# A two-layer retention kernel: work of three engines reordered around the second norm and the masked keys

## The diff under test

The second norm's statistics are taken one pair of tiles after the other, where they had been interleaved. On DVE the second normalise and the sum of the states go ahead of the bias of the last product, the queries and the first masked copy of the keys; DVE makes two of the masked copies where it made three, and ACT two. PE projects the values before the keys. The tanh reads the biased copy of its input from SBUF where it read PSUM with a bias of its own, and runs on ACT after the score copies of tile 1, where it ran ahead of the GELUs; the multiply that uses it (`gates`) runs on DVE after the masks of tile 1, where it ran ahead of those of tile 0.

```diff
@@ PE
-                        pe.wait_ge(tanh_ok, r.count(1, 1))
+                        pe.wait_ge(proj_out, r.count(2, 2))
...
+                    project(r, 2)
                     project(r, 1)
-                    project(r, 2)
@@ ACT
-                act.wait_ge(projected, r.count(OUTS, n + 1))
+                act.wait_ge(projected, r.count(OUTS, V_DONE if n == 2 else XO_DONE))
+                if n == 3 and r.past():
+                    act.wait_ge(gate_ok, r.count(1, 0))
...
-                    nc.scalar.activation(th[:, :, :], by_tile(R[OUTS - 1]), ACT.Tanh, scale=0.5,
-                                         bias=hbias[:, ly:ly + 1]).then_inc(tanh_ok, 1)
+                    act.wait_ge(proj_out, r.count(2, 2))
+                    nc.scalar.activation(th[:, :, :], xo_in[:, :, :], ACT.Tanh, scale=0.5).then_inc(tanh_ok, 1)
...
                 if has_r:
                     keys_by_token()
-                    tanh()
+                    keys(2)
...
                     copy_scores(1, 1)
+                    tanh()
                     spread_values()
@@ DVE
-                    add_retention(0)
-                    dve.wait_ge(res1, f.count(2, 1))
-                    sums(X[fst], st2, 0).then_inc(ln2, 1)
-                    add_retention(1)
...
+                    for h in range(TILES // PAIR):
+                        pair = slice(h * PAIR, (h + 1) * PAIR)
+                        add_retention(h)
+                        dve.wait_ge(res1, f.count(2, h + 1))
+                        sums(X[fst], st2, h).then_inc(ln2, 1)
+                        dve.wait_ge(ln2, f.count(6, 3 * h + 1))
+                        mean_and_variance(mv2, st2, h).then_inc(ln2, 1)
+                        dve.wait_ge(ln2, f.count(6, 3 * h + 2))
+                        shifted(vv2[:, pair], mv2[:, pair, :]).then_inc(ln2, 1)
...
                 if has_r:
                     decayed_keys()
+                if has_f:
+                    second_normalise()
+                if has_r and has_f:
+                    whole_sums()
+                if tail is not None:
+                    last_bias()
+                if has_r:
+                    decayed_queries()
                     keys(0)
                 if has_f:
-                    second_normalise()
-                if has_r:
-                    decayed_queries()
-                if tail is not None:
-                    last_bias()
-                if has_r and has_f:
-                    whole_sums()
+                    low_part(f, z2_l, F2, z2_h, z2_hok, z2_lok)
                 if has_r:
                     keys(1)
-                if has_f:
-                    low_part(f, z2_l, F2, z2_h, z2_hok, z2_lok)
-                if has_r:
-                    keys(2)
-                    gates()
...
                     mask_diagonal(1, 0)
                     mask_diagonal(1, 1)
+                    gates()
                 if fin is not None:
                     final_normalise()
```

More of the change, by code:

```diff
@@ L133, in retention_ffn @@
         pbias = sb("pbias", [P, LAYERS * OUTS])
-        hbias = sb("hbias", [P, LAYERS])
         f1bias = sb("f1bias", [P, LAYERS * HC])
@@ L207, in retention_ffn @@
         PARAMS_IN = 16 * 5
-        PREP_W, PREP_B, PREP_ALL = 1, 3, 11
+        PREP_W, PREP_B, PREP_ALL = 1, 2, 9
         PREP_POOL = 2 * 3
         IDENTITY = ACT.Identity
-        KX_DVE = 3
+        KX_DVE = 2
+        V_DONE, K_DONE, XO_DONE = 2, 3, 4
         def window(ap, c):
@@ L579, in tanh @@
                 def tanh():
-                    nc.scalar.activation(th[:, :, :], by_tile(R[OUTS - 1]), ACT.Tanh, scale=0.5,
-                                         bias=hbias[:, ly:ly + 1]).then_inc(tanh_ok, 1)
+                    act.wait_ge(proj_out, r.count(2, 2))
+                    nc.scalar.activation(th[:, :, :], xo_in[:, :, :], ACT.Tanh, scale=0.5).then_inc(tanh_ok, 1)
                 def keys(j):
-                    if j == KX_DVE:
+                    if j == QUAD - 1:
                         act.wait_ge(kd_ok, r.count(1, 1))
@@ L591, in keys @@
                                                ACT.Copy, scale=con[:, C_JM + j:C_JM + j + 1])
-                    if j == QUAD - 1:
+                    if j == KX_DVE:
                         ins.then_inc(kx_act, 1)
@@ L649, in play @@
                 if has_r:
-                    for j in range(KX_DVE, QUAD):
-                        keys(j)
+                    keys(3)
                     projection(r, 3)
@@ L764, in other_biases @@
                                         col[:, COL_F1B:COL_F1B + LAYERS * HC], ALU.add).then_inc(prep, 1)
-                dve.wait_ge(prep, PREP_ALL - 1)
-                nc.vector.tensor_scalar(hbias[:, 1:2], pbias[:, 2 * OUTS - 1:2 * OUTS], 0.5, None,
-                                        ALU.mult).then_inc(prep, 1)
             def play(s, has_r, has_f, fin, lst, tail):
@@ L832, in decayed @@
                     b = r.layer * OUTS + n
-                    dve.wait_ge(projected, r.count(OUTS, n + 1))
+                    dve.wait_ge(projected, r.count(OUTS, K_DONE if n else 1))
                     return nc.vector.scalar_tensor_tensor(
@@ L986, in play @@
                     decayed_keys()
-                    keys(0)
                 if has_f:
                     second_normalise()
+                if has_r and has_f:
+                    whole_sums()
+                if tail is not None:
+                    last_bias()
                 if has_r:
                     decayed_queries()
-                if tail is not None:
-                    last_bias()
-                if has_r and has_f:
-                    whole_sums()
-                if has_r:
-                    keys(1)
+                    keys(0)
                 if has_f:
@@ L1000, in play @@
                 if has_r:
-                    keys(2)
-                    gates()
+                    keys(1)
                 if has_r and not has_f:
@@ L1055, in _ @@
                                     ALU.add).then_inc(prep, 1)
-            dve.wait_ge(prep, 2)
-            nc.vector.tensor_scalar(hbias[:, 0:1], pbias[:, OUTS - 1:OUTS], 0.5, None, ALU.mult).then_inc(prep, 1)
             low_part(Turn(0, 0), z1_l, F[1], z1_h, z1_hok, z1_lok)
@@ L1063, in _ @@
             nc.vector.tensor_scalar(ws_ge[:, :], ws_in[:, :], 0.0, 2.0, ALU.is_ge, ALU.mult).then_inc(prep, 1)
+            dve.wait_ge(prep, 4)
+            nc.vector.tensor_scalar(ws_pm[:, :], ws_ge[:, :], -1.0, None, ALU.add).then_inc(prep, 1)
             dve.wait_ge(prep, 5)
-            nc.vector.tensor_scalar(ws_pm[:, :], ws_ge[:, :], -1.0, None, ALU.add).then_inc(prep, 1)
-            dve.wait_ge(prep, 6)
             nc.vector.tensor_tensor(ws[:, :], ws_pm[:, :], row[:, ROW_SC, :], ALU.mult).then_inc(prep, 1)
@@ L1140, in play @@
                         pair = slice(h * PAIR, (h + 1) * PAIR)
-                        inverse_root(rs2[:, pair], vv2[:, pair], ln2, f.count(6, 4 + 2 * h), rs2_ok)
+                        inverse_root(rs2[:, pair], vv2[:, pair], ln2, f.count(6, 3 * h + 3), rs2_ok)
                     pool.wait_ge(z2_ok, f.count(2, 2))
```

## What the kernel has to compute

```python
def _forward(x, ...):                       # two layers, 16 heads of 8 features
    for i in range(N_LAYERS):
        ln_x = layer_norm(x, ln1_g[i], ln1_b[i])
        p = ln_x @ proj_w[i] + proj_b[i]
        q, k, v, xo = jnp.split(p, 4, axis=-1)
        ...
        scores = jnp.einsum('bhld,bhmd->bhlm', q, k) * D[None]
        ret = jnp.einsum('bhlm,bhmd->bhld', scores, v)
        ...
        ret = ret * jax.nn.silu(xo)
        x = x + ret @ reto_w[i] + reto_b[i]
        h = layer_norm(x, ln2_g[i], ln2_b[i])
        x = x + gelu(h @ ffn1_w[i] + ffn1_b[i]) @ ffn2_w[i] + ffn2_b[i]
    return layer_norm(x, lnf_g, lnf_b)

x = x + _forward(_layernorm(x), ...)
x = x + _L0_ffn_ref(_layernorm(x), ...)     # product with the signs of a 128 x 128 matrix, scaled, clipped
```

## Where the time went without the edit

| what | before |
|---|---|
| time, median of three | 788.21 us (786.58 to 789.26) |
| profiled execution, its own time | 789.3 us |
| its span in the profile | 787.5 us |
| PE busy | 727.2 us (92%) |
| DVE busy | 607.8 us (77%) |
| ACT busy | 485.7 us (62%) |
| POOL busy | 338.6 us (43%) |
| chain that ended last, by engine | PE 71%, DVE 20%, issue 5%, ACT 3% |
| granted PE clock, mean | 0.978 of full speed |

### Its profile

How to read it: one execution, slowest core, us unless ns; L and a number is a source line. 1 busy time by engine, 2 the same in 40 slices (tenths; PEclk the granted TensorE clock), 3 DMA queues, 4 the chain that set the end, 5 groups by cost and what they waited for, 6 DMA issues and landing times.

```text
span 787.5 us, 30920 instructions
## 1 busy us (share of the span) xinstructions
PE 727.2 (92%) x12992; PEld 612.5 (78%) x12992; DVE 607.8 (77%) x2164; ACT 485.7 (62%) x914; POOL 338.6 (43%) x390
## 2 busy tenths in 40 slices
PE   5899999999999999999999999999999999999973
PEld 4778777888877788777788878787888778888862
DVE  5666778787878778797887879788787887878656
ACT  2586666656766556766566666666577665666610
POOL 6432335353534536344462544445263444526241
PEclk9799999999999999999999999999999999999985
DMA  5010000010100101001000101001010010100000
GB/s 163 3 29 3 2 3 3 3 29 3 29 3 2 29 3 30 3 2 30 19 13 2 29 2 29 3 3 30 2 30 2 3 30 2 30 3 16 2 15 27
DMA packets 19465, 13.04 MB, mean 17 GB/s; under 512 B 768, under 2 KB 18560, under 8 KB 19328
## 3 DMA queue, kind: packets, MB, share of 16 engines
q1 hardware_dynamic: 17600, 9.49, 4.2%
q10 hardware_dynamic: 1728, 1.59, 0.6%
HBM read 6.88 MB, written 4.19 MB: 14 GB/s over the span
## 4 chain that ended last, share of the span: by engine, by line
PE 71%; DVE 20%; issue 5%; ACT 3%; DMA 1%; POOL 1%; ACTq 0%; POOLq 0%
PE F L458 15%; PE R L416 15%; PE RET L446 8%; PE F L312 4%; DVE Z L719 4%; PE F L304 3%; PE RET L432 3%; PE F L446 3%; PE F L308 3%; DVE gate L870 2%; PE R L312 2%; PE F L305 2%; PE R L304 2%; PE R L308 2%; PE R L305 2%
## 5 line engine op out<-in xcount | busy, mean ns | idle before, releaser
L1080 POOL TENSOR_TENSOR rs<-vv,power 128x4 f32<-128x4 f32 (+1 forms) x144 | 132.2, 924 | 376.7 <-DVE vv L725 347.8
L883 DVE TENSOR_TENSOR S<-R,con 128x256 f32<-128x256 f32 (+1 forms) x224 | 126.3, 570 | 84.1 <-PE R L416 76.8
L416 PEld LDWEIGHTS R<-qd,kx 32*128 32x128 f32 x4096 | 128.7, 189 | 36.1 <-DVE S L883 18.3
L416 PE MATMUL R<-qd,kx 32*128 32x128 f32 (+3 forms) x4096 | 142.3, 276 | 6.6 <-DVE S L883 5.8
L458 PE MATMUL F<-w,hid 128*128 128x128 f32 x1024 | 122.8, 278 | 0.8 <-ACT hid L637 0.8
L613 ACT ACTIVATE S<-R 128x384 f32<-128x384 f32 x192 | 91.3, 489 | 49.8 <-PE R L416 40.6
L458 PEld LDWEIGHTS F<-w,hid 128*128 128x128 f32 x1024 | 116.7, 192 | 2.7 <-ACT hid L637 1.5
L637 ACT ACTIVATE hid<-F,f1bias 128x512 f32<-128x512 f32 x128 | 83.0, 686 | 25.4 <-PE F L308 25.3
L1076 POOL TENSOR_TENSOR X<-X,row 128x512 f32<-128x512 f32 x64 | 81.6, 1275 | 33.9 <-DVE Z L719 33.9
L572 ACT ACTIVATE v_in<-R,pbias 128x512 f32<-128x512 f32 x32 | 22.1, 690 | 107.5 <-PE R L308 107.5
L304 PE MATMUL F<-z_h,w_h 128*128 128x512 f32 x128 | 57.8, 452 | 27.3 <-DVE state_sum L878 13.7
(11 more groups left out here) (106 smaller groups left out, 1378.2 us busy)
## 6 DMA issues: line engine op xcount, KB each, us to landing
xin<-x_dram SPq DMA_DIRECT2D x16, 256.0 KB, 3.6
out_dram<-OUT SPq DMA_DIRECT2D x16, 256.0 KB, 2.7
w<-ffn_w_dram ACTq DMA_DIRECT2D x2, 512.0 KB, 7.3
wp<-proj_w_dram ACTq DMA_DIRECT2D x1, 512.0 KB, 4.9
row<-rows_dram SPq DMA_DIRECT2D x1, 512.0 KB, 9.5
con<-consts_dram SPq DMA_DIRECT2D x1, 370.0 KB, 5.3
wo_in<-reto_w_dram SPq DMA_DIRECT2D x1, 128.0 KB, 6.2
ws_in<-sign_w_dram SPq DMA_DIRECT2D x1, 64.0 KB, 7.5
```

Of the source, the lines that this page charges most:

```text
L416: mm = nc.tensor.matmul(window(R[g][:, 0:S_TILE], c), kx[quad(g), t * CHUNKS + c, :, :], queries, start=True, stop=True, skip_group_check= ...
L883: nc.vector.tensor_tensor(S[t][:, banks, 0:n], RB[:, banks, 0:n], causal, ALU.mult).then_inc(masked, 1)
L1080: nc.gpsimd.tensor_tensor(dst, src, power[:, 0:dst.shape[1]], ALU.pow).then_inc(done, 1)
```

## Forecast, written ahead of the run

TensorE was taken as nearly full, idling only while VectorE and ScalarE prepare the feed-forward input and first masks. Gains of about 25 us less some 11 us coming back net 14 us, giving 774 us, range 764 to 787 us.

## Measured

Change in run time: +2.3%.

The changed kernel took 806.25 us (805.48 to 808.51) against 788.58 us for the kernel before on the same chip: a ratio of 1.023, 95% interval 1.0213 to 1.0247. It is slower by about 18 us, where 774 us had been forecast.

A forecast was written before the change was run, and what follows sets the result against it.

The forecast's parts named there:

- Feed-forward input z_h ready 0.35 us sooner in each turn, 11 us: Second normalise: a 0.49 us masked key copy leaves its front, so z_h comes about 0.35 us sooner, 31 times, some 11 us.
- the 0.14 us that the forecast allowed: Second norm's statistics: lost overlap of the pairs makes the gain at z_h about 0.35 us, less than the copy's 0.49 us.
- State sum no longer waited for, 5 us: TensorE's wait for the state sum, about 1.05 us, shrinks to that for z_h, about 0.69 us: 0.35 x 13, some 5 us.
- z_l sooner, 5 us: Low part z_l on VectorE comes earlier; its 0.34 us wait should go in perhaps half of the turns: 5 us.
- The 0.34 us that the forecast used: Wait for low part z_l, expected to go where it occurs, in perhaps half of the turns.
- One key copy fewer on VectorE: Masked key copy of 0.49 us taken from in front of the second normalise; ScalarE takes over a keys copy.
- the copy costs nothing on ScalarE: The keys copy ScalarE takes over has the place and about the length of the tanh, so no cost.
- Gates no longer ahead of the first masks, most of 5.8 us: Gate multiply, up to 1.75 us, no longer holds up tile 0's masks; most of 5.8 us of masked-score waits should go.
- Late tanh and gates cost 11 us: Gates wait for the late tanh, delaying tile 2's masks and next first norm: 8 x 0.8 and 24 x 0.2, some 11 us.
- The way to the other side: Late tanh and gates delay additions and next first norm 1 us in all 32 turns: about 795 us; slower chance 0.10.

## Afterwards

### Why the prediction was wrong

The change made the kernel 17.7 us slower, where 14 us of gain had been forecast. The main cause is an order of work that makes VectorE late in three places, each worth about a third: the second norm's statistics one pair after the other, the queries behind a bias that must wait for TensorE (PE), and the late tanh and gate multiply. Together they cost 28.5 us, against some 11 us that the rest of the change gains. With the norm's interleaving alone put back the kernel took 797.1 us, with the queries alone put back ahead of the bias 796.4 us, with tanh and gates alone put back 798.0 us, and with all three 777.8 us, against 788.5 us before and 806.3 us after. A changed kernel with these three undone is thus faster than the one before by 1.4%.

A tail turn below is one that also carries the product with the signs; there are 13, and 18 plain ones. Scores(0) to scores(3) are the score matmuls of the four tiles, z_h and z_l the high and low part of the normalised feed-forward input, kd the decayed keys. Positions are microseconds from the turn's begin.

- **Feed-forward input z_h ready 0.35 us sooner in each turn, 11 us: wrong in sign.** z_h ended 0.31 us later in tail turns (7.97 against 7.66 us) and 0.10 us later in plain ones. The first part of the step is the size: taking a 0.49 us key copy from in front of the normalise was right, but taking the statistics pair by pair cost 0.47 us, not the 0.14 us that the forecast allowed. kd ended at 5.28 us of a tail turn against 4.81, and the normalise at 6.30 against 6.36. The second part is the path: z_h does not follow the normalise alone. It needs PE's transposes, and PE's queue in tail turns was itself 0.3 us late, as PE's last projection waits for the second pair's addition. In plain turns z_h stands on ScalarE behind a key copy that waits for the late kd. With the interleaving back, the normalise ended 0.5 us sooner than before the change in tail turns (5.83 us) and 0.27 us sooner in plain ones, but z_h not at all in tail turns (7.65 us) and 0.11 us sooner in plain ones. So even without the norm's loss this step was worth some 2 us, not 11.
- **State sum no longer waited for, 5 us: the size was right and came to nothing here.** That wait went from 13.7 us to nothing, but the wait for z_h stood right behind and grew from 13.0 to 24.7 us; the sum of the two fell by 2 us, and the feed-forward matmuls of a tail turn began 0.05 us sooner. With the interleaving back z_h was as early as before, and they began 0.38 us sooner, 5 us in 13 turns.
- **z_l sooner, 5 us: wrong in sign in tail turns.** PE waited 6.6 us for z_l in 13 turns where it had not waited before. The forecast looked at a plain turn and did not carry the new order through a turn with a tail. There the bias needs PE's last product; VectorE reaches it early, idles 0.44 us, and only then makes the queries, both key copies and z_l, so the first scores started 0.95 us late. Putting the queries ahead of the bias gave back 0.9 us in each tail turn and nothing elsewhere. Moving z_l ahead of the key copy left the time at 808.0 us, because the scores wait for the key copies as well, which ended no sooner. In plain turns the forecast sign was right: from the first feed-forward matmul to scores(0) they took 1.62 us against 1.77. The 0.34 us that the forecast used was idle time of PE's weight load, of which the matmuls felt 0.15 us.
- **One key copy fewer on VectorE: it bought no time in tail turns.** Before, the three copies took 0.49, 0.48 and 0.82 us; after, the two took 0.87 and 0.89 us, because both started while a GpSimd instruction ran: 1.79 us against 1.76 us. That the copy costs nothing on ScalarE fits the traces: it takes 0.73 us where the tanh took 0.69, and with the tanh back in front of the GELUs as well the kernel was the fastest of all.
- **Gates no longer ahead of the first masks, most of 5.8 us: a gain was there, but the move did not make it.** From scores(0) to scores(1) a tail turn took 2.62 us against 2.90 us, which is 0.28 x 13, about 4 us. With tanh and gates back in their old places it still took 2.62 us, in the changed kernel and with all three orders undone. What held up the first masks before was a multiply of 1.75 us that started while GpSimd's add ran; in its old place it took 0.68 us in the changed kernel and 1.25 us with all three undone. Other waits for scores appeared at scores(3), so that their sum rose from 5.8 to 12.1 us.
- **Late tanh and gates cost 11 us: right in mechanism and near in size.** Undoing them gave back 8.3 us, 0.74 us in the seven tail turns whose next first norm follows the feed-forward additions, 0.27 us in the other six, and 0.16 us in one of the two kinds of plain turn. That the count of turns was off and the total near is partly luck: 14 turns carry a final norm beside a retention part, not 8.
- **The way to the other side** named the late gates alone, 1 us in every turn, for about 795 us. They were one of three causes and cost far less in plain turns. The queries behind the bias had no price in the forecast at all.

The section "Key points" of the page "GPSIMD Engine Reference" of the Trainium skill says that GpSimd shares its SBUF interfaces with VectorE and contends with its instructions in a 2-port mode or with two SBUF inputs. The traces agree: the key copy and the gate multiply stretch beside GpSimd, while z_l, which reads PSUM, takes 0.67 to 0.69 us in every kernel.

What stays open is the split by edit of the 11 us that the rest of the change gains. By place in the turn it is 0.60 us in each tail turn, of which 0.34 us is there at scores(0) and the rest at scores(1), and 0.26 us in each plain turn, nearly all of it at scores(0). Neither the move of one key copy to ScalarE nor the normalise ahead of the copies was tried alone; only the order of values and keys was, and it is worth less than 1 us.

### What to carry to other kernels

In an engine's fixed queue, an instruction that waits for another engine delays everything behind it: before moving one forward, follow the new order through every kind of turn, the rare one too, and keep work that is ready ahead of it. Before counting a result as ready sooner, look at every queue that it passes: an earlier normalise gained nothing where the transposes behind it came in another engine's order. Statistics that depend on each other were worth interleaving across two tiles here, though the engine is never idle for long between them. When an instruction is stretched by a neighbour, removing it can move the stretch to the next one, so compare the whole stretch of work and not the one row.

### What was not expected of the hardware

- A VectorE key copy of 128x512 float32 from SBUF to SBUF took 0.47 to 0.49 us when none of GpSimd's larger instructions was running at its start, also when one began before it had ended (two copies that started 0.01 us ahead of one took 0.90 us). When it started while GpSimd's 128x512 multiply or add, or the 128x128 multiply of the state, was running, it ended about 0.28 us after that instruction did, or after its own 0.47 us where that was later; over the eight traces one of 328 such copies does not fit, in the first turn. That gives 0.82 to 0.90 us as a rule, 0.68 us beside the short multiply, and 1.50 us when it started early in the add. The gate multiply, with two SBUF inputs, took 0.68 to 0.69 us alone; started while the add ran, it ended 0.55 us after it and took up to 1.76 us. So these two do not share the time with GpSimd: they are held until its instruction is over.
- The same statistics instructions took 2.23 us from the first add to the start of kd when the two pairs were interleaved (429.00 to 431.23) and 2.69 us one pair after the other (438.62 to 441.31). In both stretches an instruction that waits for the result of the one just before it starts 0.03 to 0.04 us after that one's end, and one that does not wait for it starts mostly 0.08 us before that end. The interleaved order has four such waits fewer, at about 0.12 us each, which is the difference. The section "The DRAIN you can't avoid" of the page "VectorE: DVE Perf Modes" of the Trainium skill reports that a semaphore after each of eight copies costs nothing extra. That does not carry over to this chain, where each instruction needs the result of the one before: here the order cost 0.46 us.
